# A twelve-layer decoder kernel: soft mixture of experts in eighths with two buffers, a norm pair by pair, and two changed fetches

**Profiler page.** The page is one execution under the profiler, slowest core; times in us unless marked ns, Lnnn a source line. Parts: engine busy times, 40 slices in busy tenths (PEclk is TensorE's granted clock), DMA queues, the critical chain, the costliest instruction groups (busy, mean ns, idle before and its releaser), DMA issues. The chain is left out here.

```text
span 8550.7 us, 171417 instructions
## 1 busy us (share of the span) xinstructions
PE 6917.2 (81%) x67522; PEld 4386.5 (51%) x67522; DVE 5108.0 (60%) x9274; ACT 3660.2 (43%) x5860; POOL 1768.8 (21%) x1967
## 2 busy tenths in 40 slices
PE   4553766888887999998997999993888488869997
PEld 3331644666664666664555666661444255525555
DVE  3333337888873777772224777763887566664444
ACT  2222333666654666663232666663221244432221
POOL 1110000111112222220001222221444222223332
PEclk6665767999987999999996999996999688889998
DMA  3331001011011444440003444440000477710000
GB/s 86 109 102 45 0 15 27 20 27 28 20 26 53 111 107 107 106 100 30 0 5 84 105 106 105 107 95 11 1 1 0 97 141 147 139 37 5 5 5 8
DMA packets 608227, 496.01 MB, mean 58 GB/s; under 512 B 263066, under 2 KB 503634, under 8 KB 605810
## 3 DMA queue, kind: packets, MB, share of 16 engines
q1 hardware_dynamic: 599174, 482.33, 24.2%
q10 hardware_dynamic: 8400, 4.58, 0.2%
HBM read 420.96 MB, written 65.32 MB: 57 GB/s over the span
## 5 line engine op out<-in xcount | busy, mean ns | idle before, releaser
L3116 DVE TENSOR_REDUCE L_xattn_mx<-L_xattn_pm 128x1 f32<-128x386 f32 (+2 forms) x4096 | 2098.3, 571 | 663.4 <-PE L_xattn_pm L2980 661.0
L3086 ACT ACTIVATE L_xattn_E<-L_xattn_sc 128x800 f32<-128x800 f32 (+2 forms) x1664 | 1329.0, 836 | 886.0 <-PE L_xattn_sc L3023 695.3
L2980 PE MATMUL L_xattn_pm<-L_xattn_k,L_xattn_qb 128*128 128x386 bf16 (+2 forms) x4096 | 1231.4, 354 | 209.1 <-issue 130.2
L3023 PE MATMUL L_xattn_sc<-L_xattn_QS,L_xattn_KS 128*128 128x200 bf16 (+4 forms) x9728 | 1079.8, 242 | 47.1 <-ACT L_xattn_E L3086 45.3
L3008 PE MATMUL L_xattn_po<-L_xattn_E,L_xattn_v 128*9 128x100 f32 (+4 forms) x32768 | 927.1, 254 | 0.4 <-ACT L_xattn_E L3086 0.3
L3023 PEld LDWEIGHTS L_xattn_sc<-L_xattn_QS,L_xattn_KS 128*128 128x128 bf16 (+2 forms) x9728 | 711.2, 102 | 419.7 <-issue 217.9
L3008 PEld LDWEIGHTS L_xattn_po<-L_xattn_E,L_xattn_v 128*9 128x9 f32 (+4 forms) x32768 | 670.4, 93 | 225.5 <-issue 168.2
L2980 PEld LDWEIGHTS L_xattn_pm<-L_xattn_k,L_xattn_qb 128*128 128x128 bf16 (+1 forms) x4096 | 398.3, 105 | 569.0 <-DVE L_xattn_mx L3116 314.4
L2930 POOL COPY L_xattn_v<-L_xattn_kv 128x1408 f32<-128x1408 f32 x96 | 130.4, 1358 | 1904.8 <-PE L_xattn_po L3008 1904.6
L3086 ACT ACTIVATE L_xattn_E<-L_xattn_sc,L_xattn_biasT 128x800 f32<-128x800 f32 (+1 forms) x384 | 353.6, 925 | 383.1 <-PE L_xattn_sc L3023 379.7
L301 DVE TENSOR_TENSOR l1f_h<-l1f_sg,l1f_u 128x400 f32<-128x400 f32 x256 | 145.7, 571 | 392.1 <-PE l1f_u L276 351.9
(11 more groups left out here) (614 smaller groups left out, 12303.0 us busy)
## 6 DMA issues: line engine op xcount, KB each, us to landing
L_xattn_KS<-kparts SPq DMA_DIRECT2D x576, 361.0 KB
L_xattn_kv<-in_ctx_dram SPq DMA_DIRECT2D x96, 704.0 KB
kparts<-l0a_part SPq DMA_DIRECT2D x32, 1083.0 KB, 5.3
L_xattn_k<-kparts SPq DMA_DIRECT2D x96, 361.0 KB
l0a_kc<-in_ctx_dram SPq DMA_DIRECT2D x32, 704.0 KB
L_xattn_QS<-L_xattn_qparts SPq DMA_DIRECT2D x768, 12.5 KB
L_xattn_KS<-L_xattn_ownparts SPq DMA_DIRECT2D x384, 25.0 KB
l1a_kdram<-l1a_kd SPq DMA_DIRECT2D x64, 117.2 KB
```

Of the source, the lines that this page charges most:

```text
L2980: nc.tensor.matmul(pm[bank][0:r, 0:width], qb16[p][:, w * WQ:w * WQ + r], k16[p][:, 0 if own else w // (H // 2), cols], start=True, stop=T ...
L3023: ins = nc.tensor.matmul(sc[n % 2][0:r, at:at + GC], KS[p][:, g, first[j]:first[j] + r], QSw[p][:, g * GC:(g + 1) * GC], start=True, stop= ...
L3086: nc.scalar.activation(E[n % NE][0:r, :].rearrange("s (e w) -> s e w", e=2), src, ACT.Exp, bias=0.0 if own else biasT[0:r, j, bass.ds(b, 1 ...
L3116: nc.vector.reduce_max(mx[p][0:r, w, c:c + 1], pm[bank][0:r, 0:min(KW, KEYS - c * KW)], AX).then_inc(z["emptied"], 1)
```

**Timings so far.**

| | before |
|---|---|
| time, median of 3 runs | 8552.13 us |
| time of the profiled execution | 8552.42 us |
| its span | 8550.7 us |
| TensorE (PE) busy | 6917.2 us, 81% |
| VectorE (DVE) busy | 5108.0 us, 60% |
| ScalarE (ACT) busy | 3660.2 us, 43% |
| GpSimd (POOL) busy | 1768.8 us, 21% |
| mean granted TensorE clock | 0.867 of full speed |

**Task.**

```python
# L3_ffn: x [32, 100, 128], phi [128, 64, 32], W [64, 128, 128], b [64, 128]
logits = einsum('bmd,dnp->bmnp', x, phi)
dispatch = softmax(logits, axis=0)                 # over the batches
combine = softmax(logits.reshape(B, m, n * p))     # over the 2048 slots
slots = einsum('bmd,bmnp->bnpd', x, dispatch)
y = einsum('bnpd,nde->bnpe', slots, W) + b[None, :, None, :]
out = einsum('bnpd,bmnp->bmd', y, combine)

# L0_ffn, the weights that are fetched and transposed: 16 routed experts and a shared one, 256 wide
g, u = einsum('becd,efd->becf', x_tok, Wg), einsum('becd,efd->becf', x_tok, Wu)
eo = einsum('becf,edf->becd', gelu(g) * u, Wd)
```

**Change tried.** The fetch of the keys of batch b + 2 is issued ahead of the wait for the split of batch b. The expert weights are fetched in 22 pieces, not 103, in the block of layer 0's cross-attention in which VectorE runs a chain of 100 steps; their order in the buffer changes with them. The last layer is rewritten without loops: eighths of 256 slots, steps of two batches, two buffers of logits, so that the logits, maxima, exponentials and sums of the next eighth are laid beside the main steps of this one. The sum over the batches moves from TensorE to VectorE, copies of x and phi by GpSimd and ScalarE are left out, each PSUM tile of the main steps has one bank, not two, and the norm is done pair by pair within the last eighth, with four stores.

```diff
@@ l0_attn, the queue engine
             for b in range(B):
+                if b + 2 < B:
+                    fetch(b + 2)
                 sp.wait_ge(low, b + 1)
                 sp.dma_start(k["kparts"][b].rearrange("n d s -> d n s"), part[b % 2][:]).then_inc(parts_out[b % 2], 16)
-                if b + 2 < B:
-                    fetch(b + 2)
@@ l0_xattn, the queue engine, beside VectorE's chain
+                    for dst, src in k["nat_pieces"]:
+                        sp.dma_start(dst, src).then_inc(k["nat_in"], 16)
                     sp.wait_ge(m, 8)
                     sp.dma_start(plug_d, cnt[:]).then_inc(m, 16)
@@ l0_ffn_weights
+    rows = lambda w: w.rearrange("(c f) d -> f c d", f=128)
+    many = lambda w: w.rearrange("e (c f) d -> f (e c) d", f=128)
+    pieces = [(0, 1, shapes[0][0], shapes[0][1], True, a["L0_ffn_gate_w"])]
+    at = 1
+    for n in ("g", "u"):
+        pieces += [(at, EC, 128, D, False, many(a[f"L0_ffn_W{n}"])), (at + EC, FC, 128, D, False, rows(a[f"L0_ffn_Ws_{n}"]))]
+        at += EC + FC
+    for e in range(E):
+        pieces.append((at + e * FC, FC, D, 128, True, a["L0_ffn_Wd"][e]))
+    pieces.append((at + EC, FC, D, 128, True, a["L0_ffn_Ws_d"]))
@@ l3_ffn
-    QS = 512
+    QS = 256
...
+        NP = B // 2
+        NS = NQ * NP
+        UN = [3, 2, 2, 3, 2, 2, 2] + [0] * (NP - 7)
+        CN = [0] * 7 + [1, 1, 2, 1, 1, 2] + [0] * (NP - 13)
...
+        LG, W = [s.sb(f"LG{p}", [L, B, QS]) for p in range(2)], [s.sb(f"W{p}", [D, EQ, D]) for p in range(2)]
+        bA, bY, bC, bO = [s.ps(n) for n in ("bA", "bY", "bC", "bO")]
+        bL = [s.ps(f"bL{p}") for p in range(2)]
+        STEPS = range(-NP, NS + 2)
...
+        def units(t):
+            q, j = t // NP + 1, t % NP
+            return [(q, q * NP + u, u) for u in range(U0[j], U0[j + 1])] if q < NQ else []
+        def chunks(t):
+            q, j = t // NP + 1, t % NP
+            return [(q, q * NCH + c, c) for c in range(C0[j], C0[j + 1])] if q < NQ else []
...
+        def _(pe):
+            def slots(n):
+                pe.wait_ge(dispatched, n + 1)
+                if n >= 1:
+                    pe.wait_ge(slotsT, n)
+                for b in range(2):
+                    ins = nc.tensor.matmul(bA[:, b * QS:(b + 1) * QS], xtm[:, n % NP * 2 + b, :], dn[n % 2][:, b, :], start=True, stop=True)
+                ins.then_inc(slotted, 1)
+            def combine(n):
+                q, c = n // NP, slice(n % NP * 2 * L, (n % NP + 1) * 2 * L)
+                if n >= 1:
+                    pe.wait_ge(cexped, n)
...
+                for w in range(SUB):
+                    ins = nc.tensor.matmul(bC[:, w * 2 * L:(w + 1) * 2 * L], phi[:, q * QS + w * 128:q * QS + (w + 1) * 128], xT[:, c],
+                                           start=False, stop=True, skip_group_check=True)
+                ins.then_inc(clogged, 1)
+            def logits(q, U, u):
+                if U >= 2:
+                    pe.wait_ge(kept, U - 1)
+                for b in range(2):
+                    ins = nc.tensor.matmul(bL[U % 2][0:L, b * QS:(b + 1) * QS], xT[:, (2 * u + b) * L:(2 * u + b + 1) * L],
+                                           phi[:, q * QS:(q + 1) * QS], start=True, stop=True)
+                ins.then_inc(logited, 1)
...
+            for t in STEPS:
+                if has(t):
+                    slots(t)
+                    combine(t)
+                for q, U, u in units(t):
+                    logits(q, U, u)
+                if has(t - 1):
+                    experts(t - 1)
+                if has(t - 2):
+                    output(t - 2)
...
-                for g in range(NP):
-                    pe.wait_ge(z["exped"], NP * q + g + 1)
-                    for b in range(g * GB_, (g + 1) * GB_):
-                        ins = nc.tensor.matmul(bY[0][0:L, :], k["ident"][0:L, 0:L], LG[:, b, :], start=(b == 0), stop=(b == B - 1))
-                ins.then_inc(z["summed"], 1)
...
+            def total(q, G, c):
+                dve.wait_ge(exped, G + 1)
+                pair = lambda n: LG[q % 2][:, 2 * n:2 * n + 2, :]
+                for u in range(2 * c, 2 * c + 2):
+                    if u:
+                        dve.wait_ge(summed, sums[0])
+                        add_up(nc.vector.tensor_tensor(flat(S2[:]), flat(pair(0) if u == 1 else S2[:]), flat(pair(u)), ALU.add))
...
+            for t in STEPS:
+                if has(t):
+                    slots_out(t)
+                for u in units(t):
+                    maximum(*u)
+                for c in chunks(t):
+                    subtract(*c)
+                for c in chunks(t - 1):
+                    total(*c)
+                if has(t - 1):
+                    biased(t - 1)
+                if has(t - 2):
+                    gather(t - 2)
+                    if t - 2 >= LASTQ:
+                        finish(t - 2)
```

More of the change, by code:

```diff
@@ L183, in _, with place_ahead @@
                 scale(g)
[L186 to L193, removed]
+def place_ahead(nc, k, s, shapes, pieces):
+    k["nat"], k["nat_in"], k["nat_shapes"] = s.sb("nat", [128, len(shapes), 128]), s.sem("nat_in"), shapes
+    k["nat_pieces"] = [(k["nat"][0:r, n:n + m, 0:c].rearrange("o n i -> o (n i)") if flat else k["nat"][0:r, n:n + m, 0:c], src)
+                       for n, m, r, c, flat, src in pieces]
 def transpose_fetched(nc, k, tag, dsts):
     W, NB = 4, 4
-    nat, src = k["nat"], k["nat_src"]
+    nat, shapes = k["nat"], k["nat_shapes"]
     with ExitStack() as ctx:
@@ L983, in l0_ffn_weights @@
     E, F = a["L0_ffn_Wg"].shape[0], a["L0_ffn_Wg"].shape[1]
[L984 to L991, removed]
+    FC = F // 128
+    EC = E * FC
+    shapes = [tuple(a["L0_ffn_gate_w"].shape)] + [(128, D)] * (2 * (EC + FC)) + [(D, 128)] * (EC + FC)
+    rows = lambda w: w.rearrange("(c f) d -> f c d", f=128)
[8 more added lines that the diff above has]
+    pieces.append((at + EC, FC, D, 128, True, a["L0_ffn_Ws_d"]))
+    return shapes, pieces
 def l0_ffn(nc, k, a):
@@ L1013, in l0_ffn @@
         dst = [gT[:]]
[L1014 to L1017, removed]
+        for to in (wgT, wuT):
+            dst += [to[:, e, c * 128:c * 128 + 128] for e in range(E + 1) for c in range(FC)]
+        dst += [wdT[:, e, c, :] for e in range(E + 1) for c in range(FC)]
         transpose_fetched(nc, k, "l0ft", dst)
@@ L3185, in l3_ffn @@
             t = Stage(nc, first, "l3m")
+            xs = [t.sb(f"xs{p}", [D, L]) for p in range(2)]
             phi16, xs16 = t.sb("phi16", [D, SLOTS], BF16), [t.sb(f"xs16{p}", [D, L], BF16) for p in range(2)]
@@ new lines, in l3_ffn @@
+        CN = [0] * 7 + [1, 1, 2, 1, 1, 2] + [0] * (NP - 13)
+        NCH = sum(CN)
+        CB = B // NCH
+        U0, C0 = [sum(UN[:j]) for j in range(NP + 1)], [sum(CN[:j]) for j in range(NP + 1)]
+        assert U0[NP] == NP and CB * NCH == B and CB == 4
+        acc = s.sb("acc", [L, B, D1])
+        LG, W = [s.sb(f"LG{p}", [L, B, QS]) for p in range(2)], [s.sb(f"W{p}", [D, EQ, D]) for p in range(2)]
+        Z = [s.sb(f"Z{p}", [L, QS]) for p in range(2)]
+        M2, M, S2 = s.sb("M2", [L, 2, QS]), s.sb("M", [L, QS]), s.sb("S2", [L, 2, QS])
@@ new lines, in l3_ffn @@
+        dn, st = [s.sb(f"dn{p}", [L, 2, QS]) for p in range(2)], [s.sb(f"st{p}", [D, 2, QS]) for p in range(2)]
+        y1, Cs = [s.sb(f"y1{p}", [128, 2, SUB, D1]) for p in range(2)], [s.sb(f"Cs{p}", [128, SUB, 2 * L]) for p in range(3)]
+        rec, mean, var, scr = s.sb("rec", [L, B]), s.sb("mean", [L, B]), s.sb("var", [L, B]), s.sb("scr", [L, D])
+        bA, bY, bC, bO = [s.ps(n) for n in ("bA", "bY", "bC", "bO")]
+        bL = [s.ps(f"bL{p}") for p in range(2)]
+        (logited, kept, maxed, subbed, exped, summed, inverted, dispatched, slotted, slotsT, clogged, cexped, yed, ycopied, outed, added,
+         ones, ends, centered, squared, logged, rooted, stored) = [s.sem(n) for n in (
+            "logited", "kept", "maxed", "subbed", "exped", "summed", "inverted", "dispatched", "slotted", "slotsT", "clogged", "cexped",
+            "yed", "ycopied", "outed", "added", "ones", "ends", "centered", "squared", "logged", "rooted", "stored")]
@@ new lines, in l3_ffn @@
+        loadedW = [s.sem(f"loadedW{p}") for p in range(2)]
+        block = ctx.enter_context(nc.Block())
+        has = lambda n: 0 <= n < NS
+        STEPS = range(-NP, NS + 2)
+        LASTQ = NS - NP
+        FB = 8
+        flat = lambda ap: ap.rearrange("t b s -> t (b s)")
+        def units(t):
[4 more added lines that the diff above has]
+            return [(q, q * NCH + c, c) for c in range(C0[j], C0[j + 1])] if q < NQ else []
@@ L3269, in _ @@
         @block.sync
         def _(sp):
[L3271 to L3275, removed]
+            for q in range(NQ):
+                if q >= 2:
+                    sp.wait_ge(yed, NP * (q - 1))
+                sp.dma_start(W[q % 2][:], Wd[q * EQ:(q + 1) * EQ].rearrange("n d e -> d n e")).then_inc(loadedW[q % 2], 16)
@@ L3277, in _ @@
+            for h in range(B // FB):
```

(178 more changed lines are left out.)

147 lines of the change are left out of this document (9 added, 138 removed).

**After the run.** Change in run time: -4.6%.

The changed kernel takes 8152.1 us, the median of three runs (8151.3 to 8156.95), against 8552.13 us before: a ratio of 0.9536, 95% interval 0.9515 to 0.9558. Of the profiled executions, before has a span of 8550.7 us and after 8149.9 us, at a mean granted clock of 0.867 and 0.88.

The account below looks back on a forecast made before the run. Three stretches, each bound by something else: a late key transfer, weight fetches running alone, and TensorE with softmax work by turns in the last mixture. 8552 - 160 - 47 - 105 = 8240 us, range 8160 to 8340.

Parts of the forecast that it names:

- this wait nearly vanish: First attention, key transposes: with the fetch issued once its buffer is free, TensorE's 207.1 us wait should nearly vanish.
- the price of that wait: First attention: about 160 of the 207 us taken back; TensorE's other work and hidden softmax waits keep the rest.
- the last layer's term: Last mixture: near 793 us against 902 now, 109 less, counted as 105 because of possible waits at single banks.
- The weight fetches: Expert weights, 103 issues with nothing else running: moved behind VectorE's long chain and cut to 22, 47 us less.
- A main step: Last mixture: about 4.4 us of TensorE per batch and 512 slots, so 128 new steps take 563 us.
- The logits of seven eighths: Last mixture: logits stay on TensorE and fill its steps, seven eighths of them costing 123 us.
- Steps crowded by VectorE's work: Last mixture: VectorE's crowded exponent steps, put at about 50 us.
- The first eighth: Last mixture: a first eighth of logits ahead of the main steps, put at 45 us.
- the end: Last mixture, after the main steps: 12 us, the last norm's 50 us being the part shortened most.
- the sums leaving TensorE: Last mixture: the sums, 122.9 us, leave TensorE while the logits, 128.8 us, stay.
- The slower side: Last mixture: single PSUM banks make each of 128 steps a serial chain, 5 us more each, about 8880 us; slower 0.03.

**Why the direction was right and the size too small.**

**The main cause is the key fetch that was issued too late.** In layer 0's attention the fetch of batch b + 2 stood behind the wait for the split of batch b, and TensorE waited 207.1 us in all for the transfer. With that one edit put into the kernel before, it took 8331.7 us against 8542.4 us. So 211 of the 400 us are this edit's, and the traces of the two kernels put 205.1 us in that stretch. Giving the old order a third key buffer, so that the fetch is issued behind the store but one batch earlier, took 8339.0 us, the same within the intervals. What counted was the lead over the use, not a place ahead of a store of 1083 KB: in the trace of the new order, too, each fetch stands behind a store, 0.4 to 0.7 us later, but for a batch further ahead. A batch took 17.6 us before and 11.1 us in the changed kernel (medians). The Trainium skill, in "DMA: Bandwidth & Descriptors", section "Rules for kernel authors", advises issuing a DMA early and waiting for its semaphore late; both runs agree, with the wait down to 17.1 and 17.4 us. So the step of the prediction that had this wait nearly vanish held.

**The step that failed most: the price of that wait.** I took back 160 of the 207.1 us, with TensorE's other work filling the rest "at this clock". The traces show the wait 190.0 us shorter and TensorE's other idle time in that stretch 18.5 us longer, so 171.5 us of idle time are gone, 12 us more than I said. Another 33.6 us of its busy time are gone (302.15 to 268.56 us) with the same products, at a granted clock of 0.71 instead of 0.62. I had priced the wait and held the clock fixed. That the clock follows the idle time was shown by filling the wait with 16 useless transposes per batch: no fetch had more lead, the clock rose to 0.72, the real products took some 30 us less, and the kernel took 20 us less. The Trainium skill, "TensorE: Matmul & The Clock Gate", section "HAM oscillation — how this bites in real kernels", describes bursts of products between DMA waits that each start at the low clock. The trace agrees: with most of the waits gone, the median key transpose went from 421 to 319 ns. This term was 45 us too small, half of the miss of 88 us. The other half is the last layer's term, 33 us too small, 1 us of the weights and some 9 us in layers that the change leaves alone.

**The weight fetches were right.** I said 47 us for 103 issues with nothing beside them; the stretch is 48.4 us shorter. The new issues end at 450.9 us, and VectorE's chain runs until 492.6 us. No run had this edit alone. In the runs that keep the old fetches this stretch took 621.5 to 622.8 us, in those with the new ones 573.1 to 576.1 us.

**The last layer: right mechanism, sizes off in both directions.** I gave 793 us and counted 105 us gained; it takes 765.7 us, 138.1 us less than before.

- A main step was put at 4.4 us. In the trace the slots' products of one step and the next start 4.08 us apart where nothing waits, so 128 steps are 522 and not 563 us. Before, a batch took 138 / 32 = 4.31 us; I named the wider combine products but did not subtract what they save (eight passes of 1.14 us became four of 0.94 us). This is 41 us of the miss.
- The logits of seven eighths were put at 123 us, a figure that comes out of no row: seven eighths of the 128.8 us that I named for all of them are 113 us. Seven eighths of the 123.5 us in the changed kernel are 108 us: 15 us of the miss.
- Steps crowded by VectorE's work were put at 50 us. What remains of the 704.6 us of main steps is 704.6 - 522 - 108 = 75 us. TensorE is idle for 50.5 us of them, 46 us in 25 waits for VectorE's bias addition. The other 24 us are products that took longer than in an undisturbed step, at a granted clock of 0.94 over the main steps; this term was 25 us too small. The first eighth took 44.2 us for the 45 said, the end 17 us for 12.

**Little of the last layer's gain comes from the sums leaving TensorE.** I listed 122.9 us of sums as leaving the engine that bounds. With the sums put back on TensorE, and so off VectorE, the layer took only 13.6 us more. TensorE's idle time in the main steps fell from 50.5 to 4.3 us, and the rest of its products ran 42.6 us shorter at a clock of 1.00 instead of 0.94. The largest part that a run shows is the spreading of the softmax work over the main steps: the same work put into one step of each eighth made the layer 75 us longer, 69 us of it as idle time of TensorE. The norm done pair by pair gives 17.6 us: with it after the last step the end was 28.8 us longer and the main steps 10.8 us shorter. Each of these runs takes one thing out of the finished kernel, so their parts need not add up, and they do not split the rest of the 138.1 us among the wider products, the copies left out and the finer steps.

**The slower side did not come.** I feared that one PSUM bank per product would turn each step into a chain 5 us longer. Steps of 4.08 us, and only 46 us of waits for VectorE's bias addition in 128 steps, show that it did not: in the timeline of such steps each copy out of a bank fits behind another product of the same step.

About 9 us of the difference lie in layers that the change leaves alone. No run explains them, and they mean little: in the traces of the other runs the same code took from 6393.7 to 6417.9 us, on either side of the 6414.2 and 6405.1 us here.

**What to carry to other kernels.**

When a transfer's wait is taken off TensorE, count what is left of it and what other waits take back, and look at the granted clock of the stretch: from 0.62 it can rise, and the products themselves become shorter too (here 33.6 us on top of 171.5). A fetch into a free buffer belongs ahead of any wait in its queue that it does not need, or gets another buffer. Before work is moved off the engine that looks like the bound, look at its idle time in that very stretch: with 50 us of waits there, 119 us of products put back on TensorE, with VectorE relieved of its additions, cost 14.

**What the runs showed of the hardware that was not expected.**

VectorE's additions, subtractions and scaled sums with two inputs in SBUF get longer when GpSimd's product of logits and reciprocals runs at the same time. From the kernel after, the first norm step of the last eighth on VectorE, then GpSimd in the same stretch:

```profile
8074.77 1.66 DVE L3511 SCALAR_TENSOR_TENSOR l3f_xtm<-l3f_acc,l3f_rec,l3f_xtm 100x128 f32<-100x128 f32 x2
...
8075.02 1.27 POOL L3322 TENSOR_TENSOR l3f_dn<-l3f_LG,l3f_Z 100x512 f32<-100x512 f32 x1 [2.81 <-PE l3f_bA L3332]
```

The same pair of instructions takes 0.61 us at 8126.70 us, where GpSimd is idle. All 32 of them (duration ns min/median/max), in the kernel after and then in the run with the norm after the last step:

```profile
L3511 DVE SCALAR_TENSOR_TENSOR l3f_xtm<-l3f_acc,l3f_rec,l3f_xtm x32: 345/352/1394, 8074.8 to 8140.8; 100x128 f32<-100x128 f32 x32
```

```profile
L3510 DVE SCALAR_TENSOR_TENSOR l3f_xtm<-l3f_acc,l3f_rec,l3f_xtm x32: 342/349/352, 8133.8 to 8165.1; 100x128 f32<-100x128 f32 x32
```

With GpSimd idle none is over 352 ns; beside it one takes up to 1394 ns, 1.04 us longer, next to GpSimd instructions of 1.27 us. In the changed kernel's last layer 27 of the 64 subtractions fall beside GpSimd's product and take 1782 to 1793 ns; the other 37 take 1210 to 1226 ns. Of the 120 additions of the sums 38 fall beside it and take up to 1778 ns; the other 82 take no more than 694 ns. VectorE's copies and additions that read PSUM take no more than 693 ns beside it. In the new main steps the additions of the sums have a median of 692 ns but a mean of 850 ns, and the subtractions 1218 and 1456 ns. By mean minus median that is 112 x 0.158 + 64 x 0.238 = 33 us of VectorE's time, and it is VectorE that TensorE mostly waits for there. Before, the subtractions ran while GpSimd was idle, and all took 2284 to 2293 ns. The Trainium skill, "SBUF — State Buffer", section "SBUF: two separate sides", says that a VectorE operation with two SBUF inputs and a GpSimd operation that reads SBUF take one shared port pair in turns, for a whole instruction each; the traces agree in the main: a subtraction that started 0.56 us into a GpSimd instruction of 1.27 us, at 7561.81 us, took 0.57 us longer, roughly what was left of it. No run here took GpSimd's work away, so what it costs the kernel in the end stays open.
